# Bias of the last linear layer: a gated product added on GpSimd in place of a picked-row product on TensorE

## What was changed

The two bias rows, their split, the picking matrix and the matmul L1307 are gone; the first of the six matmuls of a bank now starts the accumulation. The bias is loaded to all partitions. Once, in the body of element 1, POOL multiplies all 16 gates by the bias (16 x 256 = 4096 values per partition). Behind each `add2`, POOL adds that product's row (512 values per partition), and the store waits for this second addition.

```diff
-            e.memset(bias_rows[:].bitcast(F32), 0.0).then_inc(s["blank"], 1)
-            e.memset(pick[:].bitcast(F32), 0.0).then_inc(s["blank"], 1)
...
             def add(b, i):
...
-                    since(e, s["y_done"], 2 * (b - 1) + i + 1)
+                    since(e, s["summed2"], 2 * (b - 1) + i + 1)
...
             def add2(b, i):
                 rows = slice(2 * i, 2 * i + 2)
                 e.wait_ge(s["gated2_done"], 2 * b + i + 1)
-                e.tensor_tensor(gated2[:, rows, :], gated2[:, rows, :], sum_of(b)[:, rows, :], ALU.add).then_inc(s["y_done"], 1)
+                e.tensor_tensor(gated2[:, rows, :], gated2[:, rows, :], sum_of(b)[:, rows, :], ALU.add).then_inc(s["summed2"], 1)
+                e.wait_ge(s["summed2"], 2 * b + i + 1)
+                e.sem_inc(s["adding"], 1)
+                if i == 0 and isinstance(b, int) and b == 0:
+                    e.wait_ge(s["gated_bias_done"], 1)
+                e.tensor_tensor(gated2[:, rows, :], gated2[:, rows, :],
+                                gated_bias[:, ds(b, 1), :].to_broadcast([P, 2, D]), ALU.add).then_inc(s["y_done"], 1)
...
+                    if slot_ == 20 and isinstance(b, int) and b == 1:
+                        e.wait_ge(s["gate2_loaded"], 16)
+                        e.wait_ge(s["small_loaded"], 96)
+                        e.tensor_tensor(gated_bias[:], gate2[:], bias_of[:].rearrange("p (o d) -> p o d", o=1).to_broadcast([P, n, D]),
+                                        ALU.mult).then_inc(s["gated_bias_done"], 1)
                     if slot_ in (20, 22) and valid(b - 2, n):
                         add2(b - 2, (slot_ - 20) // 2)
...
-                if (b, slot_) == (-1, 20):
-                    e.wait_ge(s["small_loaded"], 112)
-                    e.wait_ge(s["blank"], 2)
-                    e.tensor_copy(b_hi[LO:LO + 1], b32[LO:LO + 1]).then_inc(s["bias_hi_done"], 1)
-                    e.tensor_copy(bias_rows[0:1], twice(b32[0:1])).then_inc(s["bias_split"], 1)
...
-                    e.matmul(bank[:], pick[:], bias_rows[:].rearrange("p r d -> p (r d)"), start=True, stop=False,
-                             skip_group_check=True)
...
-                                              start=False, stop=(a, z, kc) == (*PASSES[-1], C - 1), skip_group_check=True)
+                                              start=(t % 2 == 0 and (a, z, kc) == (0, 0, 0)), stop=(a, z, kc) == (*PASSES[-1], C - 1), skip_group_check=True)
```

More of the change, by code:

```diff
@@ L822, in tail_phase @@
     t2 = m.sb("t2", [ud, D])
[L823 to L827, removed]
+    bias_of = m.sb("bias_of", [P, D])
+    gated_bias = m.sb("gated_bias", [P, n, D])
     x2 = m.sb("x2", [P, 2, T, D])
@@ L845, in tail_phase @@
         masking masked pv_copied aT_hi_done aT_lo_done den_done rec_done on_done gated_done x_done
-        small_loaded gate2_loaded t1_ready t1_done t2_ready t2_done w_ready whole_done wl_hi_done wl_split bias_hi_done
-        bias_split blank picked out_ready gated2_done y_done"""
+        small_loaded gate2_loaded t1_ready t1_done t2_ready t2_done w_ready whole_done wl_hi_done wl_split
+        gated_bias_done summed2 adding out_ready gated2_done y_done"""
     s = {name: m.sem(name) for name in names.split()}
@@ L925, in body @@
                     for dst, src in ((ldt[:], lora_down_t), (da[:], down_aux), (lut[:], lora_up_t), (uat[:], up_aux_t),
-                                     (b32[0:1], bias), (b32[LO:LO + 1], bias), (base[:], w_t.rearrange("(c p) n -> p c n", p=P))):
+                                     (bias_of[:], bias.to_broadcast([P, D])), (base[:], w_t.rearrange("(c p) n -> p c n", p=P))):
                         e.dma_start(dst, src).then_inc(s["small_loaded"], 16)
@@ L959, in _ @@
             e.memset(vaug[:].rearrange("p t c e a x -> p (t c e a) x")[:, :, HD:32], 1.0).then_inc(s["ones_set"], 1)
-            e.memset(bias_rows[:].bitcast(F32), 0.0).then_inc(s["blank"], 1)
-            e.memset(pick[:].bitcast(F32), 0.0).then_inc(s["blank"], 1)
-            e.wait_ge(s["blank"], 2)
-            for row in (0, LO):
-                e.memset(pick[row:row + 1].bitcast(F32), 1.0).then_inc(s["picked"], 1)
-            e.wait_ge(s["picked"], 2)
             def add(b, i):
@@ L1080, in prepare @@
             def prepare(b, slot_):
-                def twice(x):
-                    return x.rearrange("o (r d) -> o r d", r=1).to_broadcast([1, 2, D])
-                if (b, slot_) == (-1, 20):
-                    e.wait_ge(s["small_loaded"], 112)
-                    e.wait_ge(s["blank"], 2)
-                    e.tensor_copy(b_hi[LO:LO + 1], b32[LO:LO + 1]).then_inc(s["bias_hi_done"], 1)
-                    e.tensor_copy(bias_rows[0:1], twice(b32[0:1])).then_inc(s["bias_split"], 1)
-                    e.wait_ge(s["bias_hi_done"], 1)
-                    e.tensor_tensor(bias_rows[LO:LO + 1], twice(b32[LO:LO + 1]), twice(b_hi[LO:LO + 1].bitcast(F32)),
-                                    ALU.subtract).then_inc(s["bias_split"], 1)
                 if (b, slot_) == (-1, 27):
@@ L1304, in shared @@
                             e.wait_ge(s["wl_split"], 1)
-                            e.wait_ge(s["bias_split"], 2)
-                            e.wait_ge(s["picked"], 2)
-                    e.matmul(bank[:], pick[:], bias_rows[:].rearrange("p r d -> p (r d)"), start=True, stop=False,
-                             skip_group_check=True)
                     for t in (2 * part, 2 * part + 1):
```

## The computation

```python
def _L1_ffn_ref(hidden_states, W, b, lora_down, lora_up, down_aux, up_aux):
    lilora_weight = up_aux @ (lora_up @ (lora_down @ down_aux))
    base = jnp.einsum('bsi,oi->bso', hidden_states, W) + b
    delta = jnp.einsum('bsi,oi->bso', hidden_states, lilora_weight)
    return base + ALPHA * delta
...
    h = _layernorm(x, axis=-1) * (1 + cb) + sb
    x = x + gb * _L1_ffn_ref(h, L1_ffn_W, L1_ffn_b, ...)      # gb: one row of 256 per element
```

## The kernel as it stood

| what | value |
|---|---|
| median of 3 runs | 1998.3 us |
| profiled execution: own time / span | 1999.43 / 1997.6 us |
| PE busy, 1500 to 1900 us | 98.7 to 99.0 of each 100 us, granted clock 1.00 |
| PE busy, 1950 to 1997 us | 26.36 of 47 us, granted clock 0.84 |
| POOL busy, 1500 to 1900 us | 37 to 40 of each 100 us |
| L1307, PE (the bias matmul, 128x512) | x32, 16.5 us busy, 515 ns mean |
| L978, POOL (`add2`, 128x512) | x32, 41.1 us busy, 1285 ns mean |
| L973, POOL (`add`, 128x512) | x32, 40.9 us busy, 1281 ns mean |
| L997, POOL (masks) | x126, 78.1 us busy, 641 ns mean |
| last element: L1307, then the next matmul, start | 1985.41, 1985.97 us |
| last element: L978 of half 0 and of half 1 | 1989.54 to 1990.82, 1991.36 to 1992.62 us |
| 2048 KB of `gate2`: issued, landed | 1433.0, 10.5 us later |

### One profiled run, no edit

One profiled execution on the slowest core, in us unless ns is written; L12 is line 12 of the kernel. 1 busy time (PEld: TensorE's weight loads), 2 busy tenths in 40 slices (PEclk: granted clock), 3 DMA queues, 4 the chain that ended last, 5 costly groups with the idle time before them and its releaser, 6 DMA issues. The chain is left out here.

```text
span 1997.6 us, 50078 instructions
## 1 busy us (share of the span) xinstructions
PE 1873.1 (94%) x16538; PEld 1517.6 (76%) x16538; DVE 1398.6 (70%) x4193; ACT 1068.5 (53%) x2005; POOL 545.8 (27%) x802
## 2 busy tenths in 40 slices
PE   7988999999999999999599999997899999999995
PEld 5776677676777677776389999996688888888885
DVE  5547888787878787877366666665576776777663
ACT  3534666666666566665343333332566657566562
POOL 0033222222222222222211112112134343433423
PEclk9997999999999999999889999998899999999998
DMA  8955454454545444444231111101202121111101
GB/s 215 234 139 91 89 100 98 96 99 92 99 95 98 96 97 95 97 90 79 95 120 43 42 42 42 56 28 40 78 26 70 36 68 34 38 64 34 58 26 46
DMA packets 72001, 159.09 MB, mean 80 GB/s; under 512 B 17869, under 2 KB 25510, under 8 KB 71078
## 3 DMA queue, kind: packets, MB, share of 16 engines
q1 hardware_dynamic: 69798, 156.82, 33.0%
q10 hardware_dynamic: 2048, 0.53, 0.1%
HBM read 79.10 MB, written 27.33 MB: 53 GB/s over the span
## 5 line engine op out<-in xcount | busy, mean ns | idle before, releaser
L594 DVE CUSTOM_DVE_ANT_0 soft_nat<-soft_nat,soft_neg_mask 128x512 f32<-128x512 f32 (+3 forms) x1024 | 480.0, 514 | 124.8 <-PE soft_nat L667 106.2
L521 ACT ACTIVATE soft_pT<-soft_st 128x512 f32<-128x512 f32 x640 | 374.8, 600 | 296.2 <-PE soft_st L682 282.3
L499 POOL TENSOR_SCALAR_AFFINE_SELECT soft_pT<-soft_pT 128x256 f32<-128x256 f32 (+1 forms) x384 | 177.8, 485 | 579.2 <-ACT soft_pT L521 541.4
L682 PE MATMUL soft_st<-soft_pack 97*128 97x512 f32 (+3 forms) x1024 | 296.4, 351 | 18.9 <-ACT soft_pT L521 9.2
L667 PE MATMUL soft_nat<-soft_pack 96*128 96x512 f32 (+3 forms) x1024 | 283.0, 338 | 9.2 <-DVE soft_mcol L594 5.0
L667 PEld LDWEIGHTS soft_nat<-soft_pack 96*128 96x128 f32 x1024 | 177.3, 193 | 62.9 <-issue 30.9
L682 PEld LDWEIGHTS soft_st<-soft_pack 97*128 97x128 f32 x1024 | 166.2, 191 | 55.3 <-ACT soft_pT L521 29.8
L1720 ACT ACTIVATE ffn_g<-ffn_up 128x512 f32<-128x512 f32 x128 | 76.7, 599 | 217.8 <-PE ffn_up L1782 217.0
L698 PE MATMUL soft_pv<-soft_pT,soft_vaug 128*32 128x512 f32 (+3 forms) x2048 | 168.6, 448 | 1.5 <-ACT soft_oT L536 1.5
L997 POOL TENSOR_SCALAR_AFFINE_SELECT lin_pT<-lin_pT 128x512 f32<-128x512 f32 x128 | 79.3, 641 | 240.2 <-ACT lin_pT L1023 240.0
L1797 PE MATMUL ffn_down<-ffn_w_hi,ffn_g_lo 128*128 128x256 f32 x512 | 144.8, 283 | 0.0
(11 more groups left out here) (245 smaller groups left out, 4261.1 us busy)
## 6 DMA issues: line engine op xcount, KB each, us to landing
soft_pack<-soft_split SPq DMA_DIRECT2D x768, 64.0 KB, 2.4
set_raw<-in_ab SPq DMA_DIRECT2D x64, 320.0 KB, 15.5
soft_ln_x<-in_x SPq DMA_DIRECT2D x16, 512.0 KB, 3.6
soft_late<-in_x SPq DMA_DIRECT2D x16, 512.0 KB, 3.9
x_after<-soft_late SPq DMA_DIRECT2D x16, 512.0 KB, 2.7
ffn_x<-x_after SPq DMA_DIRECT2D x16, 512.0 KB, 4.1
x_after<-ffn_x SPq DMA_DIRECT2D x16, 512.0 KB, 2.9
lin_ln_x<-x_after SPq DMA_DIRECT2D x16, 512.0 KB, 4.1
```

The source lines that it names most:

```text
L499: e.affine_select(out=part, in_=part, pattern=[[0, part.shape[1]], [1, P]], compare_op=ALU.is_ge, fill=0.0, base=0, channel_multiplier=-1) ...
L521: e.activation(dst, bank[:], ACT.Exp, scale=float(HD) ** -0.5).then_inc(s[f"exp{i}_done"], 1)
L594: mm = e.tensor_tensor_reduce(bank[:, at:at + keys], bank[:, at:at + keys], neg_mask[:, S - keys:S], 1.0, LOWEST, ALU.add, ALU.max, cols[: ...
L682: mm = e.matmul(bank[:, at:at + S - P * t], pack[0:rows, 1, hd, P * t:P * t + P], pack[0:rows, 0, hd, P * t:S], start=True, stop=True, ski ...
```

## Forecast, written ahead of the run

TensorE was taken to set the time in the tail's steady bodies, busy 98.7 to 99.0 of every 100 us. The sum was 1998.3 - 7 + 2 + 7.7 + 1.8 = 2002.8 us, between 1998 and 2008.

## Measured

Slower: a run takes 0.62% more time than it did.

| kernel | median us | runs | ratio to before, 95% interval |
|---|---|---|---|
| before | 1998.3 | 1996.54 to 2000.91 | |
| after | 2011.4 | 2005.72 to 2013.84 | 1.0062 [1.0042, 1.0082] |

The kernel became slower by 0.6%, some 12 us (the medians are 13.1 us apart); the forecast was 4.5 us. The profiled execution of the kernel after took 2011.43 us with a span of 2009.6 us. TensorE (PE) is busy for 1.5 us less than before, GpSimd (POOL) for 49 us more. The line is from the profile's page of the kernel after.

The account below looks back on a forecast made before the run.

Parts of the forecast that it names:

- The product, +7.7 us: Element 1's body: POOL's long product (10.3 us) delays residual additions, DVE, then TensorE 6.7 us; slower clock adds 1 us.
- The steady bodies, -7 + 2 us: Tail bodies: 30 bias matmuls of 0.235 us saved give -7 us; late masks stall 13 bodies about 0.15 us each, +2.
- The last body: Last body with masks: no late-mask stall was forecast here; the +2 us covered only the 13 steady bodies.
- The end, +1.8 us: Last element: DVE's product comes 0.56 us earlier, but POOL has four dependent steps, 5.4 us in place of 3.1.
- The way to a faster kernel: POOL's product at mask rate (5.1 us), stall 1.5 us, steady slack sufficing: about 1995 us; faster by over 0.2%: chance 0.12.

## Looking back

### Why the prediction named the right side and missed the size

The forecast was 2002.8 us (1998 to 2008), made of four terms: -7 us for 30 bias matmuls of TensorE, +2 us because the masks of the last score group come late in the steady bodies, +7.7 us once for the long product, +1.8 us at the end. Measured: 2011.4 us, ratio 1.0062 [1.0042, 1.0082]. The main cause of the loss is that POOL's new work holds up what TensorE waits for. The product, as one long instruction, costs 7.0 us (the stretch around it went from 64.3 to 71.4 us; with the product in 16 pieces it was 64.3 us again). The second additions, which stand in POOL's queue ahead of the masks, cost 5.1 us over 11.5 steady bodies (402.7 us; with the additions behind the masks 397.7 us, at the same POOL work), and another 2.3 us in the last body. POOL's longer end costs 2.3 us more, and 2.9 us are left, most of them at a low granted clock whose cause stays open. Against these 19.6 us stand 5.9 us that TensorE gains by the missing matmuls; that makes the 13.7 us by which the tail phase grew in the profiled executions.

Two steps of the prediction failed: the stall of the steady bodies was put at 0.15 us a body and is 0.44, and the late masks were not counted for the last body, where they cost 2.3 us.

- **The product, +7.7 us: measured +7.0, by sizes that were off both ways.** POOL's product was to hold back the residual additions behind it, these DVE's statistics, and DVE TensorE, for 6.7 us, and the low clock behind the pause was to add 1 us. The path held, but the product ran 8.93 us where 10.3 had been scaled up from an addition of 512 values, the pause was 5.42 us, and the granted clock was 0.50 for 2.8 us behind it, which cost some 1.4 us (from the first matmul behind the pause to the second group of its kind it took 4.67 us, before 3.23). That the sum came within 0.7 us is partly luck: with the same product and a pause of 5.46 us, but the additions behind the masks, the stretch was 1.4 us longer, as the clock stayed at 0.50 for 6.0 us. The path was not the whole mechanism either. With the product moved to where POOL is idle, nothing waits for it by data, and the kernel still took 2011.2 us: DVE's `tensor_scalar` of 0.42 us was 5.35 us long and ended 0.28 us after the product. A long POOL instruction holds DVE up even without a dependence. The Trainium skill, page "SBUF — State Buffer", section "Who interferes with whom", says that DVE in a two-port mode, or with two SBUF inputs against a GpSimd instruction that reads SBUF, blocks for the whole of the other's instruction; the traces agree for both forms (5.35 us for `tensor_scalar`, 5.61 us for an instruction with two SBUF inputs).
- **The steady bodies, -7 + 2 us: the stall was sized wrong.** For the 11.5 bodies that can be compared the forecast comes to 11.5 x (0.15 - 0.47) = -3.7 us; measured is +0.9 (401.9 to 402.7 us). The forecast set POOL's growth of 2.9 us a body against a slack of 2.7 us ahead of the last masks, noted that TensorE comes 0.23 us earlier, and put the stall at 0.15 us. Its own numbers do not give that. The bias matmul of the second half stood between POOL's first addition and the values matmuls, so without it the slack is smaller by 0.23 us: 2.86 - (2.73 - 0.23) = 0.36 us a body, 4.7 us for the 13 bodies in place of 2. The traces bear this out. From POOL's first addition to the values matmuls TensorE needs 9.11 us when nothing holds it (additions behind the masks), where it needed 9.35 before; with the additions ahead of the masks it takes 9.53, and it stands idle for 0.35 us. A body is 0.44 us longer than with the additions behind the masks (35.19 and 34.75 us). POOL's growth was forecast well, at 2.9 us, and is 2.8 (its chain to the end of the masks, less idle time ahead of them, went from 6.62 to 9.43 us), but by parts that cancel: the bias additions wait 0.26 and 0.18 us for the additions that they read, two waits of 0.15 us ahead of the residual additions are gone, and one bias addition took 1.51 us in place of 1.28, as it started 0.07 us behind a `tensor_scalar` of DVE. The gain was sized wrong as well: the two bias matmuls are worth 0.36 us a body, not 0.47. Without any bias a body takes 34.76 us in place of 35.12, as 0.11 us goes into a later wait.
- **The last body: a step that was missing.** The forecast counted the late masks for the steady bodies alone and put them at nothing here. In the last body TensorE has no other element's work in front of the values matmuls, and its pause grew from 1.64 to 3.96 us. The granted clock was 1.00 there before, and 0.50 for 10 us after it in the kernel after. With the additions put behind the masks in this body only, the pause was 1.63 us, and the drain took 107.4 us in place of 110.2. Drain and end together were forecast at about +0.5 us and came to +5.8 (104.4 to 110.2 us): 2.3 of the pause, 2.3 of POOL's longer end, -1.7 of the missing bias matmuls (102.7 us with no bias at all), and 2.9 that are left. Most of these lie where the matmuls run at the lower clock: from the values matmuls of the last body to the last group of matmuls it took 29.7 us, against 27.1 with no bias at all. How much of the 2.9 us the change caused stays open: three kernels with the short pause of before and POOL's longer end took 104.5, 107.1 and 107.4 us.
- **The end, +1.8 us: near.** From POOL's first addition of the last element to the end of the span it took 2.3 us longer (8.06 to 10.36 us), as forecast; the 0.5 us that the missing bias matmul saves ahead of it was in the forecast as well, and is part of the drain.
- **The way to a faster kernel** that was named, a product at twice the rate, did not come: 4096 values took 8.93 us, 2.2 ns each, while the masks take 1.25 ns. What came closest is another order: with pieces of 256 values and the additions behind the masks the kernel took 1993.3 us, ratio 0.9987 [0.9969, 1.0004], which does not show it faster than before. With no bias computed at all it was 1988.6 us, ratio 0.9963.

In the profiled executions the tail phase, the last 570 to 600 us of the span, grew by 13.7 us and the span by 12.0; the 1.7 us between them arose in phases that the change does not touch, which differ between executions.

### What to carry to other kernels

An engine that is a third busy can have no slack where its queue holds something the bottleneck waits for: read the idle time directly ahead of that step, and compare it with the added work including each wait for its own result and each clash with another engine. Count, too, what the bottleneck gains by the change: if it arrives earlier, the slack shrinks by as much. Put added work behind such a step, not ahead of it, and cut a long one-off instruction into pieces: 16 pieces of 0.73 to 1.17 us cost nothing where one of 8.9 us cost 7 us. Do the reckoning again for the first and the last body of a pipeline, where the bottleneck has no other work to cover a wait.

### What the runs showed of the hardware

- One POOL instruction of 6.69 us made a DVE `tensor_scalar` of 128x512 float32 (SBUF to SBUF, 0.42 us otherwise) last 5.35 us, and a `scalar_tensor_tensor` with two SBUF inputs (0.69 us) 5.61 us, while a DVE `tensor_tensor` with PSUM and SBUF inputs in the same stretch kept its 0.96 us. The other way round a POOL addition of 1.28 us took 1.51 us behind a DVE `tensor_scalar`, and the mean of these additions rose from 1281 ns (placed elsewhere) to 1372 ns (after) and 1482 ns (with the slower form of DVE's step).
- POOL's time for two SBUF inputs: 0.73 us for 256 values per partition, 1.28 for 512, 2.37 for 1024, 6.69 for 3072 and 8.93 for 4096: about 2.1 ns for each value and 0.2 us for the instruction.
- With 0.27 us more in each of the four DVE steps of a body that were made in the slower form (0.69 in place of 0.42 us), the body was 0.9 us longer (one run). DVE was 70% busy over the span before; how much of the 0.9 us is DVE's own and how much comes through POOL's slower addition is not shown.
- After a pause of TensorE of some 4 us in the last body the granted clock was 0.50 for 10 us and more; after a pause of 1.6 us it stayed at 1.00 for over 10 us in two kernels and fell to between 0.52 and 0.66 over 5 us within that time in three others. So the pause alone does not foretell it. After a pause of 5.4 us in the stretch of the product it was 0.50 for 2.8 us in one kernel and for 6.0 us in another.
